# Four more result banks for the mamba steps and the query split on GpSimd in an eight-batch decoder kernel

### Which function is being tuned?

```python
x = x + mamba(layernorm(x))            # diagonal state space, 16 states, gated
x = x + cross_attention(layernorm(x))  # "x0": 16 heads of 8, 64 context rows
x = x + moe(layernorm(x))              # "s0": self-attention (16 heads, 4 used dims), top 2 of 8 experts
x = x + gqa(layernorm(x))              # "s1": self-attention, 16 heads on 4 kv heads, rotary factor
x = x + cross_attention(layernorm(x))  # "x1": 16 heads on 4 kv heads, rotary
x = x + mlp(layernorm(x))              # "f": 128 -> 512 -> 128 with gelu
# attention: softmax(q k^T * scale) v over all 256 (or 64) keys
```

### Which lines change?

The mamba steps get four banks of their own: the two of the V sums and the two of S and G, which nobody uses before those steps begin (`after_early` keeps the first V, S and G behind them; a startup matmul that used the V bank goes to the A banks). The query's second and third parts are made by GpSimd instead of VectorE, for all four attentions (`far_split`), after the split of the keys in the self-attentions. The normalised copy of x that VectorE made in T1 for mamba's residual is made by GpSimd in T6. A claim wait is dropped where the former user of the slot stands before the new one in PE's order. All five orders are new. `keep_busy` can issue identity matmuls ahead of a step marked with "+", but no order contains a "+". Everywhere else `psM[:, m, ...]` becomes `bank[m][:, ...]`.

```diff
 K_PARTS = ((2, 1, 3), (0, 5, 2), (1, 1, 1))
 
 A_BANKS, B_BANKS, P_SLOTS = 2, 2, 4
+M_BANKS, EARLY_BANKS = 2, 4
 SLOTS = 4
 Q_SETS = 2
 K_SETS = 3
...
+
+def far_split(s):
+
+    return s.L in ('x0', 's0', 's1', 'x1')
 
 
...
     if s.kind == "P3":
-        return ("DVE", "ACT") if is_cross(s) else ("DVE", "ACT", "POOL")
+        out = ("ACT", "POOL") if far_split(s) else ("DVE", "ACT")
+        return out if is_cross(s) or far_split(s) else (*out, "POOL")
     if s.kind == "Q":
...
     "POOL": (
-        "2150346701325476w004w6315722000x11122210033313100022x1110033422271133y226343y35544455z644577776665544775544466"
-        "55577z66677667"
+        "1023456677013w402w005416115700022x1133322221003331100022x1100011332212213332347yy34342555444556z67744577666755"
+        "4444677554546655577z7766677666"
     ),
...
@@ -272,24 +291,29 @@
 
 def number(batches, contexts, order):
 
-    fills, drains = [0, 0], [0, 0]
-    k = a = u = o = 0
+    fills, drains = [0] * (M_BANKS + EARLY_BANKS), [0] * (M_BANKS + EARLY_BANKS)
+    k = early = a = u = o = 0
     slots = [0] * SLOTS
     held = {}
+    place = {y: n for n, y in enumerate(order["PE"])}
     for s in order["PE"]:
         if banked(s):
-            bank = k % 2
+            bank = M_BANKS + early % EARLY_BANKS if s.L == "m" else k % M_BANKS
             before = drains[bank]
             fills[bank] += 1
             drains[bank] += drainers(s)
             s.misc = (bank, fills[bank], before, drains[bank])
-            k += 1
+            if s.L == "m":
+                early += 1
+            else:
+                k += 1
         if s.kind in ("A", "H"):
             s.a = a
             a += 1
         if s.kind in ("S", "G"):
             s.u, s.p = u, s.j * P_SLOTS + slots[s.j] % P_SLOTS
-            s.claimed = held.get(s.p)
+            y = held.get(s.p)
+            s.claimed = y if y and place[y] > place[s] else None
             held[s.p] = user(batches[s.b], s)
             slots[s.j] += 1
             u += 1
...
@@ -298,7 +322,9 @@
                 if y.L == s.L and y.kind in ("V", "F1"):
                     y.o, y.o_fill = o % 2, o // 2
             o += 1
-    place = {y: n for n, y in enumerate(order["PE"])}
+    assert all(place[find(batches[b], "T6", "m")] < place[y] for b in range(B) for y in order["PE"] if y.kind in ("S", "G", "V"))
+    for s in order["PE"]:
+        s.early = drains[M_BANKS + s.o] if s.kind == "V" else drains[M_BANKS + 2 + s.u % B_BANKS] if s.kind in ("S", "G") else 0
     assert all(place[find(batches[b], "T5", "m")] < place[find(batches[j], "Q", "x0")] for b in range(B) for j in (SLOTS - 2, SLOTS - 1))
     assert all(place[find(batches[0], "T4", "m")] < place[y] for y in order["PE"] if y.kind in ("S", "G"))
     keys = [y for y in order["PE"] if y.kind == "K" and y.L == "s0"]
...
         psM = ctx.enter_context(nc.psum_tensor("psM", [128, 2, 512], F32))
+        bank = [psM[:, 0, :], psM[:, 1, :], *(psO[:, o, :, :].rearrange("p u s -> p (u s)") for o in range(2)), psB[:, 0, :], psB[:, 1, :]]
...
@@ -788,6 +814,18 @@
                     nk = T * (H if s.L == "s0" else 4) * d
                     split(v(kf[j][:, :, :].rearrange("p t c -> p (t c)")[:, 0:nk]), (kn if s.L == "s0" else kw)[:, 0:nk // d, :], d, K_PARTS,
                           v(kres[:, 0:nk])).then_inc(k_split, 1)
+                if s.kind == "P3" and far_split(s):
+                    q, tile, _ = query_views(s)
+                    p1, p2, p3 = (parts(tile, d, w) for w in Q_PARTS)
+                    rest = qres[j][:, 0:T * H * d].rearrange("p (h d) -> p h d", d=d)
+                    if s.L == "s0":
+                        mark(pool.memset(tile[:, :, 0:MS], 0.0))
+                    if ahead(q_part1, s.after["q_part1"]):
+                        pool.wait_ge(q_part1, s.after["q_part1"])
+                    mark(pool.tensor_tensor(rest, q, p1[:, :, 0, :], ALU.subtract))
+                    mark(pool.tensor_tensor(p2, q.unsqueeze(2).broadcast_to([128, T * H, 2, d]), p1[:, :, 0:2, :], ALU.subtract))
+                    settle()
+                    pool.tensor_tensor(p3[:, :, 0, :], rest, p2[:, :, 0, :], ALU.subtract).then_inc(far_split_done, 1)
                 if s.kind == "Z":
                     drained(previous(s, "T6", "m"))
                     mark(pool.memset(vp[j][:, :], 0.0))
...
@@ -801,10 +839,14 @@
                     mark(pool.memset(value_view(vp[j], 4, 0, DEN, DEN + 1), 1.0))
                     pool.memset(value_view(vp[j], 4, 1, DEN, DEN + 1), 1.0).then_inc(late_blank, 1)
                 if s.kind == "T6":
-                    done_t3 = previous(s, "T3", "m").misc
-                    if ahead(misc_drained[done_t3[0]], done_t3[3]):
-                        pool.wait_ge(misc_drained[done_t3[0]], done_t3[3])
-                    mark(pool.tensor_tensor(m_base[s.b], x[s.b][:, :, :], m_xn[s.b], ALU.add))
+                    scale = previous(s, "T1", "m").after["rstd_ready"]
+                    if ahead(rstd_ready, scale):
+                        pool.wait_ge(rstd_ready, scale)
+                    for t in range(T):
+                        mark(pool.tensor_scalar(m_base[s.b][:, t, :], x[s.b][:, t, :], mv[s.b][:, t, 0:1], rstd[s.b][:, t:t + 1],
+                                                ALU.subtract, ALU.mult))
+                    settle()
+                    mark(pool.tensor_tensor(m_base[s.b], x[s.b][:, :, :], m_base[s.b], ALU.add))
                     settle()
                     pool.tensor_tensor(m_base[s.b], m_base[s.b],
                                        row("bout").unsqueeze(1).broadcast_to([128, T, D]), ALU.add).then_inc(base_ready, 1)
...
@@ -1105,8 +1147,6 @@
                         if s.kind == "T1":
                             mark(normalised(m_xn2[s.b], s.b, 0, rstd2))
                             normalised(m_xn2[s.b], s.b, 1, rstd2).then_inc(xn_ready, 1)
-                            for t in range(T):
-                                mark(normalised(m_xn[s.b], s.b, t, rstd))
                         else:
                             mark(normalised(xn[j], s.b, 0, rstd))
                             normalised(xn[j], s.b, 1, rstd).then_inc(xn_ready, 1)
...
@@ -1240,7 +1280,7 @@
                     mark(dve.tensor_tensor(p2, q.unsqueeze(2).broadcast_to([128, T * H, 2, d]), p1[:, :, 0:2, :], ALU.subtract))
                     mark(dve.tensor_tensor(rest, q, p1[:, :, 0, :], ALU.subtract))
                     settle()
-                    dve.tensor_tensor(p3[:, :, 0, :], rest, p2[:, :, 0, :], ALU.subtract).then_inc(q_split, 1)
+                    dve.tensor_tensor(p3[:, :, 0, :], rest, p2[:, :, 0, :], ALU.subtract).then_inc(near_split, 1)
                 if s.kind == "K":
                     if ahead(late_blank, B - SLOTS):
                         dve.wait_ge(late_blank, B - SLOTS)
...
@@ -1421,6 +1461,28 @@
                     if ahead(emptied, times):
                         pe.wait_ge(emptied, times)
 
+            def after_early(s):
+
+                first = s.o_fill == 0 if s.kind == "V" else s.u < B_BANKS
+                m = M_BANKS + s.o if s.kind == "V" else M_BANKS + 2 + s.u % B_BANKS
+                if first:
+                    if ahead(misc_drained[m], s.early):
+                        pe.wait_ge(misc_drained[m], s.early)
+
+            def keep_busy(s):
+
+                if banked(s):
+                    to = bank[take(s)]
+                elif s.kind in ("A", "H"):
+                    reuse(a_drained[s.a % A_BANKS], s.a // A_BANKS)
+                    to = psA[:, s.a % A_BANKS, :]
+                else:
+                    after_early(s)
+                    reuse(b_drained[s.u % B_BANKS], s.u // B_BANKS)
+                    to = psB[:, s.u % B_BANKS, :]
+                for n in range(s.busy):
+                    pe.matmul(to.rearrange("p (r c) -> p r c", c=128), identb[:, :], identb[:, :].unsqueeze(1).broadcast_to([128, 4, 128]), start=True, stop=True)
+
             def later(state, n):
 
                 v = decay_home(state // 4)[:, state % 4, S - n:S]
...
@@ -1548,9 +1612,12 @@
                     m = take(s)
                     pe.transpose(bf(m)[0:16, 0:128], negmax[j][:, s.q, :], identb[:, :]).then_inc(misc_filled[m], 1)
                 if s.kind == "Q":
-                    split = previous(s, "P3", s.L).after["q_split"]
-                    if ahead(q_split, split):
-                        pe.wait_ge(q_split, split)
+                    split = previous(s, "P3", s.L)
+                    if far_split(s):
+                        if ahead(far_split_done, split.after["far_split_done"]):
+                            pe.wait_ge(far_split_done, split.after["far_split_done"])
+                    elif ahead(near_split, split.after["near_split"]):
+                        pe.wait_ge(near_split, split.after["near_split"])
                     m = take(s)
                     HB = L["HB"]
                     for i, g in enumerate(groups_of(s)):
...
```

(81 more changed lines are left out.)

83 lines of the change are left out of this document (32 added, 51 removed).

### What does the profiler show before the change?

How to read it: one execution, slowest core, us unless ns; L and a number is a source line. 1 busy time by engine, 2 the same in 40 slices (tenths; PEclk the granted TensorE clock), 3 DMA queues, 4 the chain that set the end, 5 groups by cost and what they waited for, 6 DMA issues and landing times.

```text
span 723.2 us, 13291 instructions
## 1 busy us (share of the span) xinstructions
PE 616.8 (85%) x4968; PEld 421.3 (58%) x4968; DVE 524.5 (73%) x1484; ACT 438.9 (61%) x876; POOL 174.7 (24%) x335
## 2 busy tenths in 40 slices
PE   4687667899899999999867868798999998999766
PEld 1564543468585575775546543576764676876445
DVE  6417768778878967888774677767699966887752
ACT  4330133687678767786645436768778877568523
POOL 5742662104111201220232031103231001221201
PEclk9559578999999999999996889999999999999968
DMA  6700000000000000000000000000000000000000
GB/s 206 265 1 0 9 1 1 2 2 1 2 1 2 1 2 2 3 1 17 2 2 8 9 1 2 16 2 1 1 1 2 1 3 1 2 2 1 9 9 15
DMA packets 11529, 11.06 MB, mean 15 GB/s; under 512 B 4008, under 2 KB 10568, under 8 KB 11208
## 3 DMA queue, kind: packets, MB, share of 16 engines
q1 hardware_dynamic: 11464, 10.20, 4.4%
HBM read 8.86 MB, written 1.07 MB: 14 GB/s over the span
## 4 chain that ended last, share of the span: by engine, by line
PE 59%; DVE 23%; ACT 10%; issue 3%; POOL 2%; DMA 2%; ACTq 0%; SPq 0%; DVEq 0%; POOLq 0%
PE psA L1688 9%; PE psB L1675 9%; PE psO L1623 7%; PE psA L1580 6%; DVE negmax L1269 5%; PE psB L1599 5%; ACT P L962 4%; PE psM L1559 3%; PE psM L1458 2%; PE psM L1432 2%; PE psO L1614 2%; PE psM L1633 2%; PE psM L1649 1%; PE psA L1575 1%; PE psB L1593 1%
## 5 line engine op out<-in xcount | busy, mean ns | idle before, releaser
L962 ACT ACTIVATE P<-psB 128x512 f32<-128x512 f32 x320 | 177.9, 597 | 63.9 <-PE psB L1599 39.0
L1269 DVE TENSOR_REDUCE negmax<-psA 128x2 bf16<-128x512 f32 x256 | 165.2, 688 | 25.9 <-PE psA L1580 24.5
L1580 PE MATMUL psA<-kz_s,QT 128*128 128x512 bf16 x256 | 94.0, 396 | 13.0 <-DVE negmax L1269 6.3
L1599 PE MATMUL psB<-QT,kz_s 128*128 128x256 bf16 x512 | 91.2, 276 | 8.5 <-ACT P L962 5.7
L969 ACT ACTIVATE P<-psB,W 128x256 f32<-128x256 f32 x160 | 66.6, 474 | 30.6 <-PE psB L1675 25.6
L1623 PE MATMUL psO<-P,vp 128*32 128x256 f32 x1024 | 69.0, 389 | 2.6 <-ACT P L962 2.4
L1688 PE MATMUL psA<-w,P 128*128 128x128 f32 x512 | 66.3, 277 | 0.5 <-ACT P L969 0.5
L1599 PEld LDWEIGHTS psB<-QT,kz_s 128*128 128x128 bf16 x512 | 40.0, 98 | 45.8 <-ACT P L962 25.0
L1675 PE MATMUL psB<-xnT,w 128*128 128x256 f32 x256 | 65.6, 387 | 0.9 <-ACT P L969 0.9
L1688 PEld LDWEIGHTS psA<-w,P 128*128 128x128 f32 x512 | 61.8, 192 | 3.4 <-ACT P L969 0.9
L757 POOL TENSOR_SCALAR veps<-mv 128x2 f32<-128x2 f32 x40 | 9.6, 239 | 217.8 <-DVE mv L1074 217.1
(11 more groups left out here) (210 smaller groups left out, 1156.2 us busy)
## 6 DMA issues: line engine op xcount, KB each, us to landing
P<-decay_rows SPq DMA_DIRECT2D x4, 512.0 KB, 6.1
w<-expert_w SPq DMA_DIRECT2D x2, 1024.0 KB, 10.2
x<-x SPq DMA_DIRECT2D x8, 128.0 KB, 5.7
QT<-spare SPq DMA_DIRECT2D x64, 4.0 KB
y<-base SPq DMA_DIRECT2D x8, 128.0 KB, 1.8
W<-weights SPq DMA_DIRECT2D x1, 940.0 KB, 6.7
rows<-bias_rows SPq DMA_DIRECT2D x1, 680.0 KB, 7.2
wc<-state_out SPq DMA_DIRECT2D x1, 512.0 KB, 9.4
```

Of the source, the lines that this page charges most:

```text
L962: act.activation(P[:, p, :, :].rearrange("p a s -> p (a s)"), psB[:, s.u % B_BANKS, :], ACT.Exp, scale=LAYERS[s.L]["scale"]).then_inc(b_dr ...
L1269: dve.tensor_reduce(maxima(s), ps.rearrange("p (h c) -> p h c", h=2), AX.X, ALU.max, negate=True).then_inc(a_drained[s.a % A_BANKS], 1)
L1580: ins = pe.matmul(ps, QT[j][:, h // L["HB"], t * 128:t * 128 + 128], keys_of(s)[:, kv:kv + 2, :].rearrange("p h s -> p (h s)"), start=True ...
L1599: ins = pe.matmul(ps[:, i * S:i * S + S], keys_of(s)[:, kv + i, kc * 128:kc * 128 + 128], QT[j][:, h // L["HB"], :], start=True, stop=True)
```

### How long did it take before?

| | |
|---|---|
| time, median of 3 runs | 725.99 us |
| profiled execution, its time and its span | 725.04 us, 723.2 us |
| PE busy | 616.8 us (85%) |
| VectorE (DVE) busy | 524.5 us (73%) |
| ScalarE (ACT) busy | 438.9 us (61%) |
| GpSimd (POOL) busy | 174.7 us (24%) |
| chain that ended last, by engine | PE 59%, DVE 23%, ACT 10%, POOL 2%, DMA 2% |

### What was predicted before the run?

It took a chain of latencies between PE and ScalarE to bound the first stage, and a nearly full PE the body. Gains of 7 + 4 less 4 made 7 us: 719 us, 8 in 10 between 706 and 730.

### Faster or slower?

New time over old: 0.977, so faster.

The changed kernel takes 708.21 us (707.5 to 708.93, four runs) against 725.55 us, a ratio of 0.977 with a 95% interval of 0.974 to 0.979. The profiled execution took 708.9 us, its span is 707.1 us.

A forecast was written before the change was run, and what follows sets the result against it.

The forecast's parts named there:

- the first stage: Eight mamba batches through two result banks, a chain of latencies; four banks were to save 7 us.
- VectorE's relief: Attention body: moving the query split takes 53.6 us of work off VectorE, which was to buy about 4 us.
- GpSimd's slower split: Before query transposes: a split takes about 2.4 us on GpSimd against 1.7 on VectorE, costing 4 us in all.
- the claim waits: ScalarE's waits for a slot's former user, dropped by the change: counted as nothing.
- strongest way to the other side: Slower split holds up transposes, half a microsecond lost at each of 32, first stage gains little: about 733 us; slower 0.20.

### Why was the prediction wrong?

It forecast 719 us, 7 us less than before, as 7 us from the first stage, 4 from VectorE's relief, 4 lost to GpSimd's slower split, and nothing from the claim waits. The kernel takes 708.2 us, 17.3 less. The direction and the place of the first gain were right; the sum was less than half. That 708.2 us still lies within 706 to 730 is luck: the two gains were put 18 us too low, and what the split and the order of the body cost in the end, 8.4 us, was put at nothing on balance (4 won, 4 lost).

- **Main cause: the four mamba banks.** Given to the kernel before and nothing else, they took it from 723.7 to 712.6 us (ratio 0.981, interval 0.974 to 0.988). With two banks each batch's matmuls waited 0.63 us for ScalarE's three drains of the batch before. With four they do not, the clock of TensorE rises as well, and the state matmul that needs all eight batches starts at 39.8 us instead of 50.8.
- **The first stage was mis-sized, 7 us for 11.** The prediction found the right chain, but it priced PE's share of a batch at 0.69 + 1.72 = 2.4 us (transposes and input projection, T1 and T2), and then took 2 us off for VectorE's later steps. That left out T3's matmuls: of the 3.69 us from batch to batch PE was idle for 0.63 only, so at these lengths the banks would have given 0.63 us a batch and not 1.3. But the lengths are from a stretch with a granted clock of 0.50, which is 1.2 GHz. With the banks alone the clock from 30 to 50 us is 1.00, or 2.4 GHz, T2's four matmuls take 0.87 us, a batch follows the other after 1.56 us, and the state matmul itself takes 2.84 us instead of 4.52. In the changed kernel the clock is 0.97 from 30 to 40 us and 0.83 from 40 to 50; its state matmul starts at 40.45 us and takes 4.52 us still. The Trainium skill, page "TensorE: Matmul & The Clock Gate", section "What's actually happening", says that the throttled clock is the default state and that activity releases it. The trace agrees: from 24 to 28 us PE was busy 3.13 of 4 us before, and the clock stayed at 0.50; with the banks it was busy all of the 4 us, and the clock stood at 1.00 from 28 us on.
- **"The claim waits I count as nothing" was the step that failed outright.** Dropped alone from the kernel before, they gave 8.5 us (725.2 to 716.7, ratio 0.990). Put back into the changed kernel they cost 11 us (719.2 against 708.2). What they waited for was done long before; their harm is that with a second wait on an activation the wait for its data comes to stand ahead of the table load before it, at 13 of 46 loads. The idle time ahead of the table loads was 13.0 us before and is 0.8 us after.
- **VectorE's relief, put at 4 us, isn't shown by itself.** VectorE lost 46 us of work (524.5 to 478.2). Between the kernel that has the other gains and its split on VectorE (699.8 us) and the changed one (708.2 us), PE's waits for VectorE fall by 4.1 us behind the first stage (25.3 to 21.2), close to the forecast; no run gives this relief without the split on GpSimd, and the sum of both was a loss.
- **The slower split, put at 4 us, was the right worry and mis-sized.** Between the same two kernels PE's waits for GpSimd behind the first stage go from 2.0 to 23.4 us; over the whole span PE's transposes waited 27.4 us for the split. The operations were as long as forecast, 2.27 us a split for 2.4; the time from ScalarE's part of the split to its end, averaged over the 32, went from 2.1 us before to 3.0. Moving the split alone, in the kernel of 699.8 us, gave 723.0 us; there the layernorm's scale, which GpSimd makes too, also came late, behind a split that waited for ScalarE, and PE waited 13.9 us for the normalised x, 12.7 of them behind such a scale.
- **The sum.** The first stage (ratio 0.978) and the dropped waits (0.990) together gave 699.8 us, 25 us less than before. The split on GpSimd and the new order of the body then take 8.4 us back, and 708.2 us is left. With its order the split on GpSimd costs 8.4 us in all; without one, in the place that it was given, 23. The reverse run, the changed kernel with its split back on VectorE, took 724.9 us, so the orders and the split's place can't be priced one by one.

The forecast's strongest way to the other side, GpSimd holding up the transposes, did happen, though not by GpSimd being slowed to twice 2.4 us a split; the two gains it had sized at 7 us and at nothing covered it.

What stays open: whether some order would make the split on GpSimd pay, since only one order made for it is known; and whether the new order of the first stage is worth anything, since with the banks it gave 706.9 us against 712.6 without it, with overlapping intervals and a difference that arises behind 340 us, far from that stage; and how much of the first stage's gain is the clock's and how much the closed gaps', since no run changed the clock alone.

### What carries over to other kernels?

Before you price a stage at the lengths its matmuls have now, read the granted clock in those rows: work that closes the gaps can also halve the matmuls. A wait that is always satisfied is not free if it stands beside one that is not; look for idle time ahead of table loads, and at which instruction carries which wait. Work taken off a busy engine can become the new wait where it lands, and so can what stands behind it in that engine's order: take each part of a large change by itself, because here a third of the gain was lost inside it.

### What did the runs show of the hardware?

- Between 30 and 50 us the mamba stage ran at a granted clock of 0.50 to 0.62 with two banks, of 1.00 with four banks and the old orders, and of 0.83 to 0.97 in the changed kernel.
- In the kernel with the banks alone the last 50 matmuls had a granted clock of 0.77 against 1.00 before, and took 16.3 us instead of 13.2: 3 us of the lead went there. One of its four executions took 706.8 us, the others 712.5 to 714.3; whether that is the tail again, no trace shows.
- A table load of 1.283 us with no wait ahead of it starts at once behind the activation before it: 0.8 us of idle time ahead of 45 loads, against 13.0 us where the wait for the data stood ahead of 13 of the loads.
- GpSimd took its work in the order given: with a split at the head that waited 16.06 us for ScalarE, a layernorm scale whose inputs were ready at 386.98 us started only at 391.96, behind the split.
